# A Mamba mixer, attention and two expert layers on one core: roots between the taps, dt in the exponent, expert loop over four tiles, weights in parts

## The diff under test

1. Mixer: `roots` is taken out of `sums`, and each of its operations is followed by one tap of the next chunk. It stands before the last MIX_YT_LO (`rest(c, 1)`) now, and not behind it.
2. Mixer: the product of x with dt (XDT) is gone. The logarithm of dt (of at least 2e-38) is added to the exponent of the decays (PNC), on ScalarE and once for all chunks; PWD gets it the same way. LM is multiplied with XS.
3. Experts: TensorE's loop takes four tiles per turn, and reads four experts at once into four registers. The other engines' loops keep two.
4. Experts: the 3 MB of an expert are loaded by six DMAs of 512 KB. Within the loops each is awaited before the next is issued.

```diff
-        def ring_load(sp, n):
-
-            sp.dma_start(in_parts(RING[:, n % 2].bitcast(f32)), w_split[n % E].rearrange("j p n -> p j n")).then_inc(ring_loaded[n % 2], 16)
+        RING_PARTS = 6
+
+        def ring_load(sp, n, paced=False):
+
+            to, src = in_parts(RING[:, n % 2].bitcast(f32)), w_split[n % E].rearrange("j p n -> p j n")
+            for i in range(RING_PARTS):
+                x = slice(2 * i, 2 * i + 2)
+                sp.dma_start(to[:, x], src[:, x]).then_inc(ring_loaded[n % 2], 16)
+                if paced:
+                    sp.wait_ge(ring_loaded[n % 2], 16 * (n // 2 * RING_PARTS + i + 1))
...
                 sp.wait_ge(R[f]["y"], sp.value_load(ENDS[0:1, e - 2:e - 1], min_val=1, max_val=SLOTS_T))
-                ring_load(sp, f * E + e)
+                ring_load(sp, f * E + e, paced=True)
                 ring_here(sp, f * E + e)
...
+            def fetch_four(t):
+
+                eng.load(four, EXPERT[0:1, ds(t, 4)])
+
-            def next_slot(p):
+            def next_slot(p, at):
+                coming = four[at]
                 eng.reg_alu(raised, coming, E * f + 1, ALU.add)
...
-                    o = 1 - p
+                    o, at = 1 - p, (2 * odd + p + 2) % 4
                     if eng_name == "pe":
                         parts = {}
                         if there(t + 2):
-                            parts[0] = lambda: fetch_expert(t + 2)
-                            parts[2] = lambda: next_slot(p)
+                            if at == 0:
+                                parts[0] = lambda: fetch_four(t + 2)
+                            parts[2] = lambda: next_slot(p, at)
...
-            with eng.Fori(1, looped) as h:
-                body(h)
+            if eng_name == "pe":
+                with eng.Fori(0, (looped - 1) // 2) as g:
+                    body(2 * g + 1, odd=1)
+                    body(2 * g + 2, odd=0)
+            else:
+                with eng.Fori(1, looped) as h:
+                    body(h, odd=0)
...
+            dve.tensor_scalar(x, PDT, LEAST, None, ALU.max).then_inc(M["ln_in"], 1)
...
             dve.wait_ge(M["cum"], 1)
-            st(dve.tensor_scalar(PNC, BK[3][:, 0:256], -1.0, None, ALU.mult))
+            dve.wait_ge(M["ln_out"], 1)
+            st(dve.scalar_tensor_tensor(PNC, BK[3][:, 0:256], -1.0, x, ALU.mult, ALU.add))
...
             dve.tensor_tensor(PWD, PET, PNC, ALU.add).then_inc(M["act_in"], 1)
-            dve.wait_ge(M["act_out"], 2)
-            st(dve.tensor_tensor(PWD, PWD, PDT, ALU.mult))
...
-            def xdt(c, b):
-                q = 2 * c + b
-                dve.wait_ge(M["xs"], q + 1)
-                need(dve, M["y1"], q - 1)
-                dve.tensor_tensor(XDT[:, b].rearrange("p (h n) -> p h n", h=H),
-                                  XS[:, b].rearrange("p (h n) -> p h n", h=H),
-                                  spread(PDT[:, ds(q * 8, 8)], HD), ALU.mult).then_inc(M["xdt"], 1)
...
+            def roots(c, between=lambda: None):
...
+                def step(instruction):
+                    n = st(instruction)
+                    between()
+                    return n
...
+                st.after(n)
+                n = step(dve.tensor_single_scalar(bits, LN4.bitcast(i32), 1, ALU.arith_shift_right))
...
                     mask(c, 0)
-                    xdt(c, 0)
                     from_state(c, 0)
-                    xdt(c, 1)
                     increment(c, 0)
...
-                some_taps(7, 18)
+                left = list(range(7, 18))
+
+                def next_tap():
+                    if left:
+                        some_taps(left[0], left.pop(0) + 1)
+                if c is not None and not (isinstance(c, int) and c == 0):
+                    roots(c, next_tap)
+                while left:
+                    next_tap()
                 if c is not None:
                     rest(c, 1)
...
+            act.wait_ge(M["ln_in"], 1)
+            act.activation(SP_[0], SP_[0], ACT.Ln).then_inc(M["ln_out"], 1)
...
                 need(pe, M["y1_read"], q)
                 pe.wait_ge(M["masked"], q + 1)
-                pe.wait_ge(M["xdt"], q + 1)
+                pe.wait_ge(M["xs"], q + 1)
                 for h in range(H):
-                    i = pe.matmul(BK[1][:, h * HD:(h + 1) * HD], LM[:, b, h, :], XDT[:, b, h * HD:(h + 1) * HD],
+                    i = pe.matmul(BK[1][:, h * HD:(h + 1) * HD], LM[:, b, h, :], XS[:, b, h * HD:(h + 1) * HD],
                                   start=True, stop=True)
```

More of the change, by code:

```diff
@@ L34 @@
 MASKED = -1.0e30
+LEAST = 2.0e-38
 RSQRT_BITS = float(0x5f3759df)
@@ L380, in hybrid_block @@
             "decay", "masked", "y2", "st", "y1", "y2_read", "y1_read", "st_read", "y", "scaled", "ytr", "yth", "yt", "po", "po_out",
-            "xtr", "xs", "xdt", "xdec", "dx", "square", "ln", "sum", "xn", "xn_tr", "xn_t", "logits", "logits_out",
+            "xtr", "xs", "ln_in", "ln_out", "xdec", "dx", "square", "ln", "sum", "xn", "xn_tr", "xn_t", "logits", "logits_out",
             "sum_stored", "rows_stored", "x_here", "w_hi", "w_lo")}
@@ L541, in route_dve @@
             st.clear()
-        def ring_load(sp, n):
-            sp.dma_start(in_parts(RING[:, n % 2].bitcast(f32)), w_split[n % E].rearrange("j p n -> p j n")).then_inc(ring_loaded[n % 2], 16)
+        RING_PARTS = 6
[6 more added lines that the diff above has]
+                    sp.wait_ge(ring_loaded[n % 2], 16 * (n // 2 * RING_PARTS + i + 1))
         def ring_here(sp, n):
-            sp.wait_ge(ring_loaded[n % 2], 16 * (n // 2 + 1))
+            sp.wait_ge(ring_loaded[n % 2], 16 * (n // 2 + 1) * RING_PARTS)
             sp.sem_inc(weights_here, 1)
@@ L640, in experts @@
             gath, scat = (r["gath0"], r["gath1"]), (r["scat0"], r["scat1"])
-            if eng_name in ("pe", "dve"):
+            if eng_name == "dve":
                 coming = eng.alloc_register(f"{eng_name}_coming_{f}")
@@ L646, in experts @@
             if eng_name == "pe":
+                four = [eng.alloc_register(f"tile_expert{i}_{f}") for i in range(4)]
                 up_slot, down_slot = ([eng.alloc_register(f"{n}_slot{p}_{f}") for p in range(2)] for n in ("up", "down"))
@@ L791, in there, with body @@
                 return not isinstance(x, int) or x < SLOTS_T
-            def body(h, parts=(0, 1)):
+            def body(h, parts=(0, 1), odd=None):
+                odd = h % 2 if odd is None else odd
                 for p in parts:
                     t = 2 * h + p
-                    o = 1 - p
+                    o, at = 1 - p, (2 * odd + p + 2) % 4
                     if eng_name == "pe":
@@ L834, in experts @@
             if eng_name == "pe":
-                fetch_expert(0)
+                fetch_four(0)
                 pe_transpose(0, 0, 0)
                 pe_transpose(1, 0, 1)
-                next_slot(0)
+                next_slot(0, 0)
                 pe_ready(0)
-                pe_up(0, 0, 0, {0: lambda: fetch_expert(1)})
-                pe_up(0, 0, 1, {1: lambda: eng.reg_mov(down_slot[0], up_slot[0]), 2: lambda: next_slot(1)})
+                pe_up(0, 0, 0)
+                pe_up(0, 0, 1, {1: lambda: eng.reg_mov(down_slot[0], up_slot[0]), 2: lambda: next_slot(1, 1)})
                 pe_ready(1)
@@ L867, in experts @@
             splits = f == 0 and eng_name in ("act", "pool")
-            looped = SLOTS_T // 2 - (1 + 6 * splits)
+            looped = SLOTS_T // 2 - (2 if eng_name == "pe" else 1 + 6 * splits)
             body(0)
-            with eng.Fori(1, looped) as h:
-                body(h)
+            if eng_name == "pe":
[5 more added lines that the diff above has]
+                    body(h, odd=0)
             for h in range(looped, SLOTS_T // 2):
@@ L1155, in rsqrt4 @@
[L1155 to L1168, removed]
@@ L1170, in sums @@
-            def sums(c):
+            def roots(c, between=lambda: None):
                 summed, normed = not isinstance(c, int) or c <= NC, not isinstance(c, int) or c >= 2
+                def step(instruction):
+                    n = st(instruction)
+                    between()
+                    return n
                 if summed:
                     dve.wait_ge(M["square"], 2 * c)
-                    st(dve.tensor_scalar(LN4[:, 0:2], SS[:, ds(2 * c - 2, 2)], 1.0 / DI, EPS, ALU.mult, ALU.add))
+                    n = step(dve.tensor_scalar(LN4[:, 0:2], SS[:, ds(2 * c - 2, 2)], 1.0 / DI, EPS, ALU.mult, ALU.add))
@@ L1176, in sums @@
                 if normed:
                     dve.wait_ge(M["sum"], c - 1)
-                    st(dve.tensor_scalar(LN4[:, 2:4], LNV2[:, :, 1], EPS, None, ALU.add))
-                st.after()
-                rsqrt4()
+                    n = step(dve.tensor_scalar(LN4[:, 2:4], LNV2[:, :, 1], EPS, None, ALU.add))
+                bits = LNP4.bitcast(i32)
+                st.after(n)
+                n = step(dve.tensor_single_scalar(bits, LN4.bitcast(i32), 1, ALU.arith_shift_right))
```

(26 more changed lines are left out.)

## The computation

```python
def mixer(u):                                   # 8 heads of 64, state 128
    z, xBC, dt = split(u @ W_in.T)              # 512, 768, 8
    xBC = silu(causal_depthwise_conv(xBC, conv_w, conv_b))   # 4 taps
    x, Bm, Cm = split(xBC)
    dt = softplus(dt + dt_bias)
    A = -exp(A_log)
    # scan: h = h * exp(dt A) + (dt x) (outer) B;  y = h . C
    y = ssd_scan(dt, A, x, Bm, Cm) + D * x
    y = y * silu(z)
    y = y * rsqrt(mean(y * y) + EPS) * norm_w
    return y @ W_out.T

def experts(x):                                 # 8 experts, 2 for each token
    gates = normalised_top2(softmax(x @ Wr.T + br))
    for e in range(8):
        a, b = split(x @ Wl1[e] + bl1[e])       # 256 -> 2 x 512
        y_e = (silu(a) * b) @ Wl2[e] + bl2[e]   # 512 -> 256
    return sum_e(gates[e] * y_e)

x = x + mixer(layernorm(x))
x = x + experts(layernorm(x))
x = x + attention(layernorm(x))
x = x + experts(layernorm(x))
```

## Baseline

| what | value |
| --- | --- |
| time, median of 3 runs | 1888.59 us (1887.05 to 1891.28) |
| profiled execution | 1885.14 us, span 1883.4 us |
| mean granted TensorE clock | 0.948 |
| busy, share of the span | PE 87%, PEld 72%, DVE 72%, ACT 42%, POOL 40% |
| stretch 210 to 510 us (mixer): busy in each 30 us | PE 27.8 to 28.2, DVE 27.6 to 28.3, ACT 25.6 to 26.0 |
| stretch 760 to 930 us (first experts): busy in 170 us | PE 160.5, DVE 110.7, ACT 41.9, POOL 87.7 |
| stretch 1660 to 1883 us (second experts): busy in 223 us | PE 202.0, DVE 143.3, ACT 53.3, POOL 113.2 |

### Its profile

How to read it: one execution, slowest core, us unless ns; L and a number is a source line. 1 busy time by engine, 2 the same in 40 slices (tenths; PEclk the granted TensorE clock), 3 DMA queues, 4 the chain that set the end, 5 groups by cost and what they waited for, 6 DMA issues and landing times. The chain is left out here.

```text
span 1883.4 us, 35995 instructions
## 1 busy us (share of the span) xinstructions
PE 1640.7 (87%) x9680; PEld 1362.7 (72%) x9681; DVE 1355.9 (72%) x3074; ACT 791.1 (42%) x1645; POOL 757.6 (40%) x845
## 2 busy tenths in 40 slices
PE   3789999999863899999897599999994899999897
PEld 3678778778753677777775488888883677777775
DVE  6379999999968566666665577777768666666665
ACT  2378888888840222222232344544430222222221
POOL 2233654644610455555475212212110455555554
PEclk9999999999975999999999799999995899999999
DMA  4000343443445444443532303100002244444532
GB/s 148 28 1 23 116 137 125 153 139 124 154 140 204 130 115 112 111 112 64 141 70 37 123 24 100 37 30 28 23 29 104 36 112 116 112 112 90 136 49 39
DMA packets 118270, 173.53 MB, mean 92 GB/s; under 512 B 19632, under 2 KB 73136, under 8 KB 117840
## 3 DMA queue, kind: packets, MB, share of 16 engines
q1 hardware_dynamic: 90816, 134.76, 20.9%
q0 software_dynamic: 27408, 38.22, 12.4%
HBM read 111.73 MB, written 61.21 MB: 92 GB/s over the span
## 5 line engine op out<-in xcount | busy, mean ns | idle before, releaser
L751 ACT ACTIVATE HIDDEN_HI<-BK 128x512 fp32r<-128x512 f32 x142 | 85.1, 599 | 567.4 <-PE BK L718 567.4
L708 PE MATMUL BK<-RING,TOKENS_HI 128*128 x568 | 240.6, 424 | 8.0 <-issue 4.2
L705 PE MATMUL BK<-RING,TOKENS_HI 128*128 x568 | 246.4, 434 | 0.0
L711 PE MATMUL BK<-RING,TOKENS_LO 128*128 x568 | 228.2, 402 | 0.0
L243 PE MATMUL BK<-RING,HIDDEN_HI 128*128 x568 | 171.8, 303 | 3.8 <-DVE HIDDEN_LO L829 3.1
L671 POOL COPY IDC<-IDX 128x1 int32 (+1 forms) x142 | 103.9, 732 | 150.0 <-DVEq L146 130.9
L673 POOL DMA_INDIRECT KEEP<-xn_dram,IDC x142 | 143.7, 1012 | 41.1 <-POOL IDC L671 41.1
L244 PE MATMUL BK<-RING,HIDDEN_HI 128*128 x568 | 159.9, 281 | 0.0
L1090 DVE SCALAR_TENSOR_TENSOR PHASE<-PHASE 128x256 f32<-128x256 f32 x288 | 138.3, 542 | 29.2 <-ACT PHASE L1446 29.2
L245 PE MATMUL BK<-RING,HIDDEN_LO 128*128 x568 | 158.5, 279 | 0.0
L708 PEld LDWEIGHTS BK<-RING,TOKENS_HI 128*128 128x128 f32 x568 | 109.0, 192 | 55.6 <-issue 41.4
(11 more groups left out here) (304 smaller groups left out, 4866.6 us busy)
## 6 DMA issues: line engine op xcount, KB each, us to landing
RING<-w_split SPq DMA_DIRECT2D x16, 3072.0 KB, 12.4
X<-in_w SPq DMA_DIRECT2D x24, 512.0 KB, 3.6
w_split<-SPLIT_HI SPq DMA_DIRECT2D x24, 512.0 KB, 3.5
w_split<-SPLIT_LO SPq DMA_DIRECT2D x24, 512.0 KB, 4.5
X<-in_b SPq DMA_DIRECT2D x2, 4096.0 KB, 17.4
X<-in_u SPq DMA_DIRECT2D x2, 2048.0 KB, 12.4
X<-in_u SPq DMA_DIRECT2D x16, 256.0 KB, 2.9
acc_dram<-KEEP SPq DMA_DIRECT2D x16, 256.0 KB, 3.2
```

The costliest lines, as they stand in the source:

```text
L705: eng.matmul(out, XFH[:, p, x], hi, start=k == 0, stop=False)
L708: eng.matmul(out, XFH[:, p, x], lo, start=False, stop=False)
L711: i = eng.matmul(out, XFL[:, p, x], hi, start=False, stop=k == KD - 1)
```

## Measured

Run time went down by 0.83%.

The kernel with the change took 1873.05 us (median of 4 runs, 1870.72 to 1875.19) against 1888.0 us (the runs before with one more): a ratio of 0.9917, 95% interval 0.9897 to 0.9938. About 15 us were saved, a third of the 47 that the forecast had summed up. That is under the 2% from which a change is called faster here; the forecast had given so small a difference a chance of 0.03. The profiled execution has a span of 1868.9 us.

A forecast was written before the change was run, and what follows sets the result against it. Experts were taken as bound by TensorE, the mixer by VectorE and TensorE, both almost full. Savings of 27 + 14 + 6 = 47 us, rounded down a little, gave 1844 us, range 1822 to 1866.

The forecast's parts named there:

- the weights in parts: Expert loops: with six awaited parts a gather stands behind half a megabyte, not three; 80% of 34 us back, 27 us.
- the loop over four tiles: Expert loops: one jump and one fetch for four tiles saves 35 x 0.46 = 16 us, of which 14 counted.
- the mixer: Mixer, 16 chunks: products by dt go, roots come ahead of the last MIX_YT_LO; 0.4 us x 15 chunks, 6 us saved.
- a loop closes through the last MIX_YT_LO: Mixer: MIX_YT_LO, projection out, z, first mask and back form a loop, losing 2.3 and gaining 2.0 us on VectorE.
- the two products by dt, 2.3 us, leave the same loop: Mixer: two products by dt, 1.16 us each, go from VectorE's work in the loop that closes at MIX_YT_LO.
- VectorE's saved time turns into waits: Mixer: VectorE's saved time mostly becomes a wait for TensorE at the first mask; 0.4 us a chunk counted.
- the reloads cost some 34 us: Expert loops: of TensorE's 46.4 us of waits for gathered tokens, 34 us fall near reloads of 3 MB of weights.
- four fifths come back: Expert loops: 80% of the 34 us of waits near the weight reloads was expected back, 27 us.
- 0.46 us for each jump saved: Expert loops: tiles alternate between 5.61 and 5.15 us, the long one after the jump; saves 0.46 us per four tiles.

## Looking back

### Why the prediction was wrong

The forecast was 1844 us, a saving of 47 us summed from three terms: 27 for the weights in parts, 14 for the loop over four tiles, 6 for the mixer. The kernel took 1873.05 us. The direction was right; the terms of the mixer and of the parts failed, and the third came out by luck. In the mixer VectorE makes two low parts of its output for TensorE in each chunk, MIX_YT_LO: the first ahead of eleven taps of the next chunk, the last behind them.

**The mixer: a loss of 9 us where a gain of 6 was counted. One of two misses of some 15 us; its cause is shown: the roots between the taps, which make TensorE wait for the last MIX_YT_LO.** With the roots alone put back behind the last MIX_YT_LO, and all else as in the change, the kernel took 1852.46 us instead of 1873.05, and a chunk 27.85 us instead of 29.31 (28.33 before). The forecast saw that a loop closes through the last MIX_YT_LO and that the roots lengthen it. It sized them at 2.0 us; they measure 1.46 (9.82 against 8.36 us from the first to the last MIX_YT_LO). The step that failed is the other side of that sum: that the two products by dt, 2.3 us, leave the same loop. They stand before the first MIX_YT_LO, which has to wait for ScalarE's MIX_YT_HI: with the products gone VectorE waited 1.77 us for GpSimd and 0.54 for ScalarE. (That VectorE's saved time turns into waits came true, but for ScalarE and GpSimd and not for TensorE at the first mask.)

The rest of the way round, from the last MIX_YT_LO over TensorE's projection, ScalarE and back to the first, was 19.5 to 19.6 us with the products (28.33 less 8.77), without them (27.85 less 8.36), and without them and with the roots moved (29.31 less 9.82). So the products did not shorten it. What they were in was a second loop of the same length: last tap, ScalarE's silu and first taps (some 6.3 us), VectorE's whole chunk (some 22), last tap. Before, both were at 28.3 us, and TensorE waited 0.8 us in each chunk for the last MIX_YT_LO. Taking dt out frees the second loop only: with dt in the exponent and the roots not moved the chunk took 27.84 us. The 0.49 us gained are near to what the way from the first to the last MIX_YT_LO lost (8.77 to 8.36 us): the eleven taps took 4.43 us instead of 5.45, of which the first, beside GpSimd's split of weights, had taken 1.49, while an addition took 1.79 instead of 1.17.

TensorE then no longer waited for the last MIX_YT_LO at all (from 210 to 508 us), and came to it just as it was ready: in the kernel with the roots put back VectorE ended it at 345.08 us, and TensorE's projection began at 345.25. What sets the 27.84 us is TensorE's own work, some 26.3 us in a chunk, with three short waits; the longest, 0.7 us, is for VectorE's two operations behind the first MIX_YT_LO. So by TensorE's busy time the mixer had at most some 2 us in a chunk to give, whatever VectorE saved. With the roots between the taps TensorE waits for the last MIX_YT_LO again, up to 1.3 us in each chunk (13.8 us from 210 to 510 us), and that is the loss. Moving the roots alone, with the products kept, lengthened the chunk to 30.9 us; there the second loop is the longer one.

Why the roots cost anything at all: in their old place VectorE would have waited for ScalarE's first taps of the next chunk anyway. With the products gone that wait is 0.73 us with the roots in their old place and 3.33 with the roots moved away. They were free there, and the forecast charged nothing for losing that place. That MIX_YT_LO alone is late is not the whole story: with it placed behind the sixth of the eleven taps, chunks stayed at 29.17 to 30.04 us, since the last tap is late as well.

**The weights in parts: 27 us counted, 10.5 measured alone and 11.4 to 15.9 on top of the loop over four tiles (with the roots moved, and with the roots put back; one profile each).** That the reloads cost some 34 us was about right: in the kernel before, the twelve tiles that met a reload took 7.2 to 9.5 us instead of 5.4, 36 us too much in all. The step that failed is that four fifths come back because a gather would stand behind half a megabyte and not three. A gather does not stand behind the load. It took 6.3 to 6.6 us while a 12.4 us load ran, landing before that load had ended, so it was served beside the load; and issuing the six parts at once changed nothing for the better (expert stretches 872.1 us, 866.9 with one DMA). The Trainium skill has it on the page "DMA: Bandwidth & Descriptors", section "Queues, rings and completion order": a DMA engine takes turns between the queues that have work. The trace agrees with that: the gather's 6.58 us end at 1539.3, the load, issued at 1529.0, lands at 1541.8.

Only the pauses help: a part awaited before the next took some 4.2 us, so the six take 25 us instead of 12.4. Half the rate lasts twice as long: gathers took 4.4 to 4.9 us in several tiles of each reload, still more than a tile leaves room for (TensorE waited 37 times instead of 15, 53.4 us instead of 46.4), and once in each expert loop a short expert was through before its successor's weights were there (a tile of 9.64 us in the first loop, one of 8.74 in the second).

So TensorE's waits as a whole did not shrink, and what the parts gave is for the most part something that the forecast had at nothing: TensorE's clock. In the kernel before it fell six times in the expert loops to the lower of its two levels, 1.2 and 2.4 GHz, for 3.4 us each time, around the end of a wait of 2.1 to 2.9 us for a gather beside a reload. With the loop over four tiles and one DMA such waits reached 3.6 us, and the clock stood 27.3 us at the lower level; with the change it fell once (3.4 us), behind a wait of 1.99 us for late weights, and with the roots put back not at all. That last kernel differs from the one with 27.3 us in the parts alone. Its waits in the expert loops are 3.0 us shorter, and the 27.3 us at half the clock lost some 12.7 (an estimate: matmuls came every 0.43 us there and every 0.23 at the upper level); together 15.7 of the 15.9 us that the parts gave.

**The loop over four tiles: 14 us counted, 12.5 measured without the parts (the loop and dt in the exponent, with one DMA and the roots in their old place; read in the expert stretches).** The size was right by luck: two errors cancel. The forecast took 0.46 us for each jump saved. In fact four tiles fell from 21.5 to 20.7 us, since a fetch costs 0.16 us in every tile too (with a fetch in each tile and the loop of four the short tiles took 5.17 to 5.29 us, 5.0 to 5.1 without). That is some 28 us over 142 tiles. More than half of it did not arrive. At the reloads a faster TensorE waits longer for the same gather: 56.0 us of such waits with the faster tiles, 46.4 before. And its clock stood 27.3 us at the lower level in the loops, 20.5 before.

The sum of what was measured: 12.5 for the loop and, as the rest, 11.4 for the parts are the 23.9 us that the experts gave; the mixer's 9.0 come off, and attention's 0.5; that leaves the 14.5 us by which the profiled span fell.

### What to carry to other kernels

Work that fills a wait is free; before it is moved, ask what the wait's other end is (here the next chunk's first taps), and what now comes later. When an engine is busy in all of a stage, follow each loop of handovers round once, from one chunk to the same point of the next: an operation is worth something only if it lies in all loops of that length. An engine that is nearly full sets how much another engine's savings can bring. A large transfer beside small urgent ones is made kind by pauses, not by cutting, and the pauses must still fit the shortest time until the data are needed. Look at the granted clock beside the waits: here many short waits cost less than a few long ones of the same sum.

### What the runs showed of the hardware

- TensorE's loop: a turn costs some 0.5 us beyond its work (5.70 us for the tile behind the jump, 5.17 to 5.29 for the others that fetch too), and a register load from memory 0.16 us. Four loads at once behind the jump cost no more than one there: 5.66 to 5.75 us against 5.63 to 5.72. The Trainium skill has some 200 ns for each register, even in bulk ("Runtime: NRT & Kernel Launch", section "Instruction fetch mechanics"); the trace comes near it for the single load (0.16 us), not for four, unless the jump hides them.
- VectorE: a small dependent operation (128x4) took a turn of 0.20 us in a row of its like, and only 0.07 to 0.08 us between two taps (taps came every 0.40 us alone, every 0.47 with a root between).
- VectorE beside GpSimd: the same addition of 128x512 (Y and DX) took 1.17 us in one kernel and 1.79 in another, both while GpSimd split weights. What decides between the two no run here shows.
- TensorE's clock: behind the gather that landed at 1539.3 us in the kernel before, for which TensorE had waited 2.86 us, its matmuls came 0.43 us apart, and the same ones 0.23 from 1544.0 on; the granted clock was 0.50 from 1539.3 to 1542.7 and 1.00 behind that, the lower and the upper of its two levels, 1.2 and 2.4 GHz. A stall so costs more than its wait. Over the spans the mean granted clock was 0.948 before and 0.953 after; in the mixer, from 210 to 508 us, it was 1.00 in both.
